# Graph network and expert layers on one core: the last stage sums gated expert outputs and normalised rows on PE in PSUM, in groups; the first combining stores its table in groups; the second sort's records are loaded once

**Profiler page.** One profiled execution on the slowest core, in us unless ns is written; L12 is line 12 of the kernel. 1 busy time (PEld: TensorE's weight loads), 2 busy tenths in 40 slices (PEclk: granted clock), 3 DMA queues, 4 the chain that ended last, 5 costly groups with the idle time before them and its releaser, 6 DMA issues. The chain is left out here.

```text
span 3306.4 us, 63373 instructions
## 1 busy us (share of the span) xinstructions
PE 2349.6 (71%) x8174; PEld 1496.4 (45%) x8175; DVE 1683.3 (51%) x4754; ACT 849.8 (26%) x3093; POOL 2065.8 (62%) x2135
## 2 busy tenths in 40 slices
PE   2989666666674999993067777787776777479970
PEld 1444333333364677662034444455443444356650
DVE  8778555555553222221555555543555555633338
ACT  1444333333330222221022222222222222112220
POOL 3777677777766777776477777722777777024430
PEclk9999877777775999997578788888888887579995
DMA  1100134434412111111333333312333333431122
GB/s 57 42 2 2 44 127 130 130 130 130 130 31 89 34 33 31 34 33 35 120 114 117 105 117 118 105 47 69 103 105 105 105 105 105 157 109 62 63 74 94
DMA packets 133735, 276.12 MB, mean 84 GB/s; under 512 B 48273, under 2 KB 78587, under 8 KB 130182
## 3 DMA queue, kind: packets, MB, share of 16 engines
q0 software_dynamic: 91616, 195.37, 20.1%
q1 hardware_dynamic: 35158, 72.83, 6.1%
q10 hardware_dynamic: 6864, 6.90, 0.6%
HBM read 237.86 MB, written 37.09 MB: 83 GB/s over the span
## 5 line engine op out<-in xcount | busy, mean ns | idle before, releaser
L661 POOL DMA_INDIRECT seg_table_G<-table,wbuf x1248 | 1184.6, 949 | 555.7 <-issue 357.7
L752 PE MATMUL bank<-seg_table_G,seg_table_hot 128*128 x2640 | 998.9, 513 | 629.5 <-DVE seg_table_hot L695 300.9
L752 PEld LDWEIGHTS bank<-seg_table_G,seg_table_hot 128*128 128x128 f32 x2640 | 545.4, 237 | 1065.9 <-issue 1009.0
L738 ACT ACTIVATE seg_table_wl<-wbuf,minus 128x1 f32 x1320 | 375.7, 294 | 820.7 <-SPq L646 521.5
L702 DVE TENSOR_TENSOR wbuf<-wbuf,bank 128x256 f32 (+1 forms) x1320 | 555.6, 421 | 23.0 <-issue 4.7
L695 DVE TENSOR_SCALAR seg_table_hot<-iota_row,seg_table_wl 128x128 f32<-128x128 f32 x880 | 266.3, 303 | 456.1 <-ACT seg_table_wl L738 447.6
L198 POOL DMA_INDIRECT records<-rec,pos_dst x416 | 405.3, 974 | 126.8 <-issue 126.8
L1124 ACT ACTIVATE ff_hT<-bank,ff_b 128x128 f32<-128x128 f32 x704 | 194.5, 377 | 643.6 <-PE bank L1083 643.6
L1091 PE MATMUL bank<-wbuf,ff_hT 128*128 x1408 | 326.5, 381 | 8.3 <-ACT ff_hT L1124 3.5
L1073 PE MATMUL bank<-wbuf,ff_xT 128*128 x704 | 327.9, 601 | 2.5 <-DVE ff_xT L1137 1.5
L357 PE MATMUL bank<-wbuf 128*128 128x416 f32 x768 | 281.0, 527 | 52.0 <-ACT wbuf L323 52.0
(11 more groups left out here) (240 smaller groups left out, 1961.8 us busy)
## 6 DMA issues: line engine op xcount, KB each, us to landing
seg_table_G<-table,wbuf POOLq DMA_INDIRECT x1248
wbuf<-in_m_w SPq DMA_DIRECT2D x8, 2048.0 KB
wbuf<-in_m_w SPq DMA_DIRECT2D x16, 1024.0 KB, 5.4
slots_y<-ff_y SPq DMA_DIRECT2D x56, 128.0 KB
records<-rec,pos_dst POOLq DMA_INDIRECT x416
table<-wbuf SPq DMA_DIRECT2D x2, 3200.0 KB
tokens_x<-wbuf ACTq DMA_DIRECT2D x10, 640.0 KB
cb_Y<-tokens_y SPq DMA_DIRECT2D x5, 1280.0 KB, 6.0
```

What stands on the lines that cost most here:

```text
L661: pool.indirect_dma_start(G[:, a:a + D], None, table[:, :], bass.IndirectOffsetOnAxis(recs[:, t + 1, 0:1].bitcast(i32), 0))\
L738: act.activation(wl[:, b, 1:2], r[:, 2:3], ACT.Identity, bias=minus[:, ds(blk[j], 1)]).then_inc(s_wl, 1)
L752: pe.matmul(banks[b % RES][:, 0:WIDE], hot[:, b, :], G[:, ds(at[j], WIDE)], start=True, stop=True)\
```

**Timings so far.**

| what | value |
|---|---|
| time, median of 3 runs | 3308.83 us (3306.03 to 3310.39) |
| the profiled execution's own time | 3308.12 us |
| its span in the trace | 3306.4 us |
| busy over the span | PE 71%, DVE 51%, ACT 26%, POOL 62% |
| first combining: gathers and gated sums | 1551.8 to 1617.5 us |
| first combining: normalised rows; store; next phase | 1619.6; 1635.3; 1647.1 us |
| last stage: normalised rows | 3215.0 to 3230.1 us |
| last stage: gated sums and statistics | 3230.4 to 3278.1 us |
| last stage: scaling and final rows | 3279.0 to 3298.8 us |

**Computes.**

```python
x = x + _L0_gnn_ref(_layernorm(x), src, dst, edge_weight, W, b)
x = x + _L0_ffn_ref(_layernorm(x), ...)           # top 2 of 8 experts, weighted sum
x = x + _L1_gnn_ref(_layernorm(x), edge_index, ...)  # two graph means, each then linear
x = x + _L1_ffn_ref(_layernorm(x), ...)           # the end stage below

def _L1_ffn_ref(x, ...):
    ...
    moe = jnp.sum(topk_w[..., None] * sel, axis=2)
    y = x + moe
    mu = jnp.mean(y, axis=-1, keepdims=True)
    var = jnp.var(y, axis=-1, keepdims=True)
    return (y - mu) / jnp.sqrt(var + EPS) * gamma + beta
```

**Patch.**

1. The first combining is unrolled. The variance, the root, the reciprocal and the five normalised rows are made for each group of 5 blocks, those of one group between the gated sums of the next, and table 1 is stored in five DMAs of 640 KB, one for each group.
2. The records of the second sort are loaded in that same phase. The two SAGE graph sums load no records, and their engines do not wait for any.
3. The last stage is a phase of its own. ScalarE writes the normalised row block and, from the identity, two diagonal matrices of the gates; PE adds the row and the two gated outputs in one PSUM bank by three matmuls; VectorE takes the statistics from PSUM, then scales and finishes a block while later groups are summed; GpSimd adds beta to the residual rows. Blocks are stored as they are finished.

```diff
@@ -596,7 +596,6 @@
                     "rec", "zero", "wl", "hot", "seg", "acc", "done"))
                 s_g = [sem(f"g{b}") for b in range(GB)]
                 s_w, s_merge, s_ready = sem("w"), sem("merge"), sem("ready")
-                pool_ready, act_ready = ((s_ready, 1), (s_ready, 2)) if which == 0 else ((s_rec, 16), (s_rec, 16))
...
@@ -645,13 +644,15 @@
                                 sp.wait_ge(s_g[b], t * 16 + 16)
                                 sp.sem_inc(s_done, 1)

-                    sp.dma_start(recs[:, 1:, :], rec_dram[which].rearrange("(p t) c -> p t c", p=P))\
-                        .then_inc(s_rec, 16)
+                    if which == 0:
+                        sp.dma_start(recs[:, 1:, :], rec_dram[0].rearrange("(p t) c -> p t c", p=P))\
+                            .then_inc(s_rec, 16)
                     extra_sp(sp, s_w, relay)

                 @block.gpsimd
                 def _(pool):
-                    pool.wait_ge(*pool_ready)
+                    if which == 0:
+                        pool.wait_ge(s_ready, 1)
                     for t in range(EC):
                         if t % (GB // 2) == 0:
                             at_least(pool, s_done, t - GB // 2)
@@ -668,8 +669,8 @@
-                    dve.wait_ge(s_rec, 16)
                     if which == 0:
+                        dve.wait_ge(s_rec, 16)
@@ -722,7 +723,8 @@

                 @block.scalar
                 def _(act):
-                    act.wait_ge(*act_ready)
+                    if which == 0:
+                        act.wait_ge(s_ready, 2)
@@ -1251,6 +1253,8 @@
                                 at_least(dve, s_agg, (t - 1) * RG + (b + 1))
                                 dve.nop(nofuse=True)
                                 dve.bn_stats(st6[:, b, :], r).then_inc(s_bn, 1)
+                                if m == 0 and t > 0:
+                                    post_dve(dve, ch, post, t - 1, b)
@@ -1261,16 +1265,21 @@
                             dve.bn_aggr(agg[:, b, :], st6[:, b, :]).then_inc(s_agg, 1)
                         dve.wait_ge(s_agg, t * RG + RG)
                         dve.tensor_copy(stats[:, ds(t * RG, RG), :], agg[:, :, :]).then_inc(s_cp, 1)
+                        if m == 0:
+                            dve.wait_ge(s_cp, t + 1)
+                            v = stats[:, t * RG:(t + 1) * RG, 1]
+                            dve.tensor_scalar(v, v, EPS, None, ALU.add).then_inc(post["var"], 1)

                     if m == 1:
                         dve.wait_ge(post["w"], 32)
-                    if to_tokens:
+                    if m == 0:
                         for t in range(NB // RG):
-                            turn(t, t % 2)
-                    else:
-                        turn(0)
-                        with dve.Fori(1, NB // RG) as t:
                             turn(t)
+                        for b in range(RG):
+                            post_dve(dve, ch, post, NB // RG - 1, b)
+                        return
+                    for t in range(NB // RG):
+                        turn(t, t % 2)
                     dve.wait_ge(s_cp, NB // RG)
                     dve.tensor_scalar(stats[:, :, 1], stats[:, :, 1], EPS, None, ALU.add).then_inc(post["var"], 1)
@@ -1363,19 +1372,33 @@
         def post0_sems(ctx):
-            p = {k: new_sem(f"post0_{k}") for k in ("var", "root", "ln", "tab")}
+            p = {k: new_sem(f"post0_{k}") for k in ("var", "root", "ln", "tab", "recs")}
             return p

-        def post0_dve(dve, ch, p):
-            ln_rows_dve(dve, p["ln"])
+        def post0_dve(dve, ch, p, g, b):
+            if b == 0:
+                dve.wait_ge(p["root"], g + 1)
+                ch.link(dve.reciprocal(stats[:, g * RG:(g + 1) * RG, 1], stats[:, g * RG:(g + 1) * RG, 1]))
+            n = g * RG + b
+            dve.tensor_scalar(rows(acc, n), rows(resid, n), stats[:, n:n + 1, 0], stats[:, n:n + 1, 1],
+                              ALU.subtract, ALU.mult).then_inc(p["ln"], 1)

         def post0_act(act, p):
-            ln_root_act(act, p["var"], p["root"], 1)
+            for g in range(NB // RG):
+                act.wait_ge(p["var"], g + 1)
+                v = stats[:, g * RG:(g + 1) * RG, 1]
+                act.activation(v, v, ACT.Sqrt).then_inc(p["root"], 1)

         def post0_sp(sp, p, fetch_rows):
-            sp.wait_ge(p["ln"], NB)
-            sp.dma_start(table_view(tab[1]), acc[:, 0:NB * D].rearrange("p (t d) -> p t d", d=D)).then_inc(p["tab"], 16)
-            sp.wait_ge(p["tab"], 16)
+            sp.dma_start(wbuf[:, GAP + 3:GAP + 3 * (EC + 1)].rearrange("p (t f) -> p t f", f=3),
+                         rec_dram[1].rearrange("(p t) c -> p t c", p=P)).then_inc(p["recs"], 16)
+            for g in range(NB // RG):
+                a, e = g * RG, (g + 1) * RG
+                sp.wait_ge(p["ln"], e)
+                sp.dma_start(table_view(tab[1])[:, a:e, :], acc[:, a * D:e * D].rearrange("p (t d) -> p t d", d=D))\
+                    .then_inc(p["tab"], 16)
+            sp.wait_ge(p["tab"], 16 * NB // RG)
+            sp.wait_ge(p["recs"], 16)

         moe_combine(0, post0_dve, post0_act, post0_sp, post0_sems, False)

@@ -1658,42 +1681,145 @@
         moe_experts(1, m2_w, m2_b1, m2_b2, False, True)
...
-        def post1_dve(dve, ch, p):
...
-        moe_combine(1, post1_dve, post1_act, post1_sp, post1_sems, True)
+        with phase() as ctx:
...
+            SLOTS, RING2 = 8, 2
+            Y = sb(ctx, "end_Y", [P, 2, 2 * RG, D])
+            x_in = sb(ctx, "end_x", [P, RING2, D])
...
+            block = ctx.enter_context(nc.Block())
+
+            def y_bank(n):
+                return banks[n % SLOTS][:, 0:D]
+
+            @block.sync
+            def _(sp):
+                def fetch(g):
+                    at_least(sp, s_y, (g - 1) * RG)
+                    sp.dma_start(Y[:, g % 2, :, :], yt_dram[g * 2 * RG * P:(g + 1) * 2 * RG * P, :]
+                                 .rearrange("(t p s) d -> p t (s d)", p=P, s=2)).then_inc(s_in[g % 2], 16)
+
+                fetch(0)
+                sp.dma_start(bet[:, :], beta.partition_broadcast(P)).then_inc(s_w, 16)
+                sp.dma_start(gam[:, :], gamma.partition_broadcast(P)).then_inc(s_w, 16)
+                fetch(1)
+                for g in range(NB // RG):
+                    if g + 2 < NB // RG:
+                        fetch(g + 2)
+                    for n in range(g * RG, (g + 1) * RG):
+                        sp.wait_ge(s_up, n + 1)
+                        if n < NB - 1:
+                            sp.dma_start(out[n * P:(n + 1) * P, :], rows(resid, n)).then_inc(s_out, 16)
+                        else:
+                            sp.dma_start(out[n * P:NODES, :], resid[0:TAIL, n * D:]).then_inc(s_out, 16)
+                sp.wait_ge(s_out, NB * 16)
+
+            @block.gpsimd
+            def _(pool):
+                pool.wait_ge(s_w, 32)
+                for n in range(NB):
+                    pool.wait_ge(s_row, n + 1)
+                    pool.tensor_tensor(rows(resid, n), rows(resid, n), bet[:, :], ALU.add).then_inc(s_beta, 1)
+
+            @block.scalar
+            def _(act):
+                def operands(n):
+                    b = n % RING2
+                    at_least(act, s_y, n - RING2 + 1)
+                    for s in range(2):
+                        act.activation(diag[:, b, s, :], ident[:, :], ACT.Copy, scale=prob[:, s, n:n + 1])
+                    act.activation(x_in[:, b, :], rows(resid, n), ACT.Identity, bias=nmr[:, n:n + 1],
+                                   scale=stats[:, n:n + 1, 1]).then_inc(s_row, 1)
+
+                def root(g):
+                    act.wait_ge(s_var, g + 1)
+                    v = ys[:, g * RG:(g + 1) * RG, 1]
+                    act.activation(v, v, ACT.Sqrt).then_inc(s_root, 1)
+
+                act.wait_ge(s_nmr, 1)
+                for n in range(NB):
+                    operands(n)
+                    g, b = divmod(n, RG)
+                    if g > 0 and b == RG // 2:
+                        root(g - 1)
+                root(NB // RG - 1)
+
+            @block.tensor
+            def _(pe):
+                for n in range(NB):
+                    g, b = divmod(n, RG)
+                    pe.wait_ge(s_row, n + 1)
+                    if b == 0:
+                        pe.wait_ge(s_in[g % 2], g // 2 * 16 + 16)
+                    at_least(pe, s_scaled, n - SLOTS + 1)
+                    to = y_bank(n)
+                    pe.matmul(to, ident[:, :], x_in[:, n % RING2, :], start=True, stop=False)
+                    pe.matmul(to, diag[:, n % RING2, 0, :], Y[:, g % 2, 2 * b, :], start=False, stop=False)
+                    pe.matmul(to, diag[:, n % RING2, 1, :], Y[:, g % 2, 2 * b + 1, :], start=False, stop=True)\
+                        .then_inc(s_y, 1)
+
+            @block.vector
+            def _(dve):
+                ch = Chain(dve, s_dve)
```

(69 more changed lines are left out.)

**Estimate beforehand.** Three waits in a row set the time: the first combining's end, the SAGE sums' records and VectorE's last stage. 20.5 + 8 + 37 = 65.5 us off 3308.8 gave 3243 us, 8 times in 10 between 3234 and 3256.

**After the run.** New time over old: 0.986, so faster.

The kernel now takes 3261.01 us (median of 4 runs, 3256.87 to 3266.64) where the kernel before took 3307.43 (4 runs): a ratio of 0.986, 95% interval 0.9843 to 0.9877, 46 us less. The profiled execution took 3261.75 us and its trace spans 3260.0 us. Between marks that both traces have, the 46.4 us between the two spans lie as follows.

The account below looks back on a forecast made before the run.

Parts of the forecast that it names:

- GpSimd's addition of beta: Last stage: strongest way to the other side; at 5 us a block, stage 130 us, time 3318 us; 0.02 for slower.
- the last stage: From 3214.5 us to the end: 92 us before, 55 us afterwards, so 37 us less.
- the first combining: Only five rows and a fifth of the store remain behind the last gather; next phase begins about 20.5 us earlier.
- The load of the edge records: Both SAGE graph sums: 4.1 us from load's issue to first gather; both loads come off the path, 8 us.
- Three matmuls: Last stage, PE: 0.7 us at the full clock, from eight taking 1.89, or 1.4 us at half of it.
- the pace of the last stage: VectorE sets it, just ahead of PE: some 1.35 us a block, 34 us in all.
- The two ends of the stage: Last stage: first outputs land in about 6 us; filling, last group's 5 us, stores' lag and landing bring 34 to 55.
- The limits named beside the sum: Last stage: PE at half clock in step with ScalarE, or fetches and stores sharing DMA engines; either up to 12 us.

**Why the prediction was wrong.**

The forecast was 3243 us in a range of 3234 to 3256; the kernel took 3261.01. The direction and the larger part of the gain were right: 46 us came off, where 65.5 were forecast. The 19 us between them come from three terms of the forecast, all too hopeful.

1. **GpSimd's addition of beta was priced at its own time; its presence in the program cost about 9 us.** This is the largest of the three, and without the addition the time is inside the range. The forecast counted it only as work of the last stage, harmful if it took 5 us a block, and put what it does to the rest of the program at nothing. It takes 0.75 us a block and nothing on the path waits for it. But every indirect DMA that GpSimd issues in the program became 7 to 9 ns slower in the median, from the first ones at 49 us on: the median gather of the graph sums went from 946 to 953 ns. About 2,100 such DMAs run one behind the other, and in the three graph sums, the sending of records and the first combining they set the pace. With the addition left out of the changed kernel, 55.4 us came off the kernel before instead of 46.4 (ratio 0.9833 against 0.986, with intervals that just overlap). With the new last stage alone in the kernel before, some 12 us were lost in front of that stage. With one such addition put into the kernel before, behind all its gathers, that kernel became 0.41% slower (0.27% to 0.55%), about 15 us. So the addition's presence is shown as the cause; these runs put its size at 9, 12 and 15 us, and how it slows the DMAs stays open. The Trainium skill (GPSIMD Engine Reference, section 2.1, Instruction dispatch) says that a small resident dispatcher on each core finds the entry for an instruction's opcode and calls it, in software. No run here shows whether the 7 to 9 ns arise there.

2. **The load of the edge records, taken from the head of the two SAGE sums, was priced at 4 us in each; the two gave 3 us together.** The gathers did start 4 us sooner, and no engine waits for records any more. With only this part of the change the kernel went from 3305.92 to 3302.83 us. The wait moved: VectorE clears the accumulator for 5.65 us at the start of each sum. In the second sum the first one-hot matrix could not be made before the clearing ended, and one gather under it took 3.6 us instead of 0.95; in the first sum GpSimd stood 2.9 us in front of PE after eight gathers. With the second sum's accumulator cleared in the phase ahead, that sum's gathers ran through in 524.9 us instead of 527.9, so there the clearing is shown as the cause; for the first sum it is only argued. The Trainium skill (SBUF — State Buffer, section "SBUF: two separate sides") says that a VectorE instruction in a 2-port mode keeps GpSimd from writing its DMA descriptors until it ends. Whether the clearing is such an instruction no run here shows, and the trace agrees in part at most: the slow gather ended 0.9 us behind the clearing, but the three before it, which overlapped the same clearing, took 0.95 us each, and so did the six gathers under the clearing of the first sum.

3. **Three matmuls were priced at 0.7 us at the full clock; they take 1.30, and the waits beside them were left out of the sum.** A row of eight PE records was read as eight matmuls of the program; each f32 matmul leaves two records, so it was four. VectorE was therefore named as the pace of the last stage, and it was PE, with ScalarE close behind (1.2 us a block where 0.9 was forecast). The stage took 60.2 us where 55 were forecast. From its first matmul to the start of the last block's statistics it needed 41.6 us: 25 blocks at 1.30 us are 32.5, the 0.25 us of every second block are 3.0, the lower clock of the first two blocks adds 2.6, the activation table that ScalarE loads (1.28 us) held PE back by 1.2, and ahead of the sixteenth block PE waited 2.3 us for a fetch. The program puts that fetch behind the stores of the first five blocks: it was issued at 3226.3 us, though PE had done with its buffer at 3224.2. With one matmul a block left out, the 41.6 us fell to 37.0. VectorE worked for 34.0 us in the stage, the 34 that the forecast had for its pace, so PE's 35.5 are only some 1.5 us more. The other 6.1 are the clock, the fetch and the table; the forecast named the first two as limits beside its sum and left out the third. The two ends of the stage took 18.6 us, some 2 less than the forecast left for them. The Trainium skill (FP8 and Floating Point Precision, TensorE Precision Notes) says that a true fp32 matmul makes four passes through the array. As an estimate from that, if a pass takes one cycle a column, 4 x 256 columns at 2.4 GHz are 0.427 us; the trace agrees, with 0.43 at the upper clock.

What held: the first combining. Behind the statistics of its last group only five rows and the store of the last fifth of the table stayed, and the stretch from its first gather to the next sum's first gather fell by 24.3 us where 24.6 were forecast. The limits named beside the sum were real, but smaller than the 12 us feared: the late fetch cost 2.3 us, and PE ran at half clock for its first 4.5 us only, which cost 2.6.

5.8 us in the last stage (31.2 came off where 37 were forecast), about 5 in the records and about 9 in the slower GpSimd DMAs make some 20, against 19.1 between the spans' 46.4 and the forecast; routing and the second expert layer gave back 1.6. Without the addition of beta the kernel took 3254.20 us, inside the range of 3234 to 3256.

**What to carry to other kernels.**

Price a new instruction not only where it runs. When a stretch that the change does not touch moves, compare the median of its commonest instruction in both traces, and then put the suspected instruction alone into the old program. Before a busy time is divided by a count of rows, find out how many records one operation of the program leaves. A load taken from the head of a phase gains only what the next wait behind it allows, here the clearing of an accumulator.

**What the runs showed of the hardware.**

- One elementwise addition on GpSimd in the last stage of the program, or 25 of them, made its indirect DMAs 7 to 9 ns slower in the median (946 to 953 ns, and 949 to 957 in a second pair of programs), even those more than 3,000 us ahead of it; the one addition cost some 15 us of 3309 in a program of about 2,100 such DMAs.
- A loop of 25 turns on VectorE took 0.74 us a turn instead of 0.51 in a program that differed by a clearing moved into a phase ahead of it; the other seven programs had 0.51 to 0.54. The cause is open.
- A gather that was issued under a VectorE clearing of 5.65 us took 3.6 us instead of 0.95, while the three before it, which overlapped the same clearing, took 0.95, and so did all six under the same clearing in the sum before. With the clearing moved away, none of that sum's first gathers was slow.
- An f32 matmul of 256 columns left two records on PE and took 0.43 us at a granted clock of 0.99, and 0.85 at 0.50.
